# New step lists for four compute engines, without the dummy matmuls between the steps

## The edit

```diff
--- before.py
+++ after.py
@@ -1581,48 +1581,48 @@
 
 ORDER = {
     "tensor": (
-        "st:0 idle0:5 st:1 st:3 idle2:3 st:2 idle5:2 st:5 st:9 st:6:8 st:10 idle4:1 pc:0 pc:7 pc:1 pc:5 pc:12 "
-        "st:4 pc:19 pc:8 pc:20 pc:14:16 pc:26 pc:33 pc:21 pc:34 pc:28 pc:23 pc:40 pc:47 pc:31 pc:35 pc:22 pc:30 "
-        "pc:37 pc:54 pc:42 pc:55 pc:49 pc:44 pc:29 pc:56 pc:61 pc:36 pc:45 pc:51 pc:43 pc:63 pc:59 pc:58 pc:50 "
-        "pc:65 pc:70 pc:72 pc:77 pc:67 kv:0 pc:84 pc:79 pc:57 pc:73 pc:86 pc:64 pc:81 pc:91 pc:71 pc:98 pc:93 "
-        "pc:78 ec0:2 pc:87 ec0:4 pc:85 pc:100 pc:105 pc:92 pc:107 ec0:8 pc:101 pc:99 pc:114:115 ec0:10 pc:106 "
-        "pc:121 ec0:12 pc:109 pc:129 ec0:14:15 pc:137 ec0:16:18 idle0:4 ec0:20 ec1:2 kv:1 ec1:4 kv:2 idle2:2 "
-        "as0:0 ec1:8 as0:2 idle7:5 as0:4 ec1:10 as0:9 ec1:12 idle6:6 ao0:0 ec1:14:18 as0:14 ec1:20 as0:19 ao0:4 "
-        "ao0:2 idle5:4 ao0:8 as1:0 ao0:6 as1:2 ao0:12 ao0:10 as1:4 ao0:14 as1:9 ao0:16 idle0:4 ao1:0 as1:14 ao1:4 "
-        "idle0:1 mx0:0 ao1:2 as1:19 mx0:2 ao1:6 mg0:0 ao1:8 mg0:3 idle3:2 ao1:10 idle3:3 mg0:6 mx0:9 ao1:12 "
-        "mx0:10:11 mg0:9 ao1:14 mx0:14 mg0:12 mx0:13 ao1:16 mx0:16 mg0:15 mx0:17 mx0:19 mg0:18 mx0:20 mx0:23 "
-        "mg0:21 mx0:22 mx1:0 mg0:24 mx0:25:26 mx1:2 mx0:28:29 mg1:0 mg1:3 mx0:31:32 mg1:6 mg1:9 mx0:35 mg1:12 "
-        "mx1:9 mg1:15 mx1:10:11 mg1:18 mx1:13:14 mx1:17 mx1:16 mg1:21 mx1:19:20 mx1:23 mx1:22 mg1:24 mx1:25:26 "
-        "mx1:29 mx1:28 idle6:1 mx1:32 mx1:35 "
+        "st:0:1 st:3 st:2 st:9 st:5:8 st:10 pc:0 pc:7 pc:1 pc:5 pc:12 st:4 pc:19 pc:8 pc:20 pc:14:16 pc:26 pc:33 "
+        "pc:21 pc:34 pc:28 pc:23 pc:22 pc:40 pc:30 pc:47 pc:35 pc:42 pc:31 pc:54:55 pc:29 pc:37 pc:49 pc:56 "
+        "pc:36 pc:44 pc:51 pc:61 pc:45 pc:43 pc:63 pc:70 pc:58 pc:50 pc:59 pc:65 kv:0 pc:77 pc:84 pc:67 pc:57 "
+        "pc:72:73 pc:64 pc:79 pc:81 pc:86 pc:71 pc:91 pc:93 pc:78 pc:98 ec0:2 pc:87 pc:100 ec0:4 pc:85 pc:105 "
+        "pc:107 pc:92 ec0:8 pc:101 pc:99 pc:114:115 ec0:10 pc:106 ec0:12 pc:121 pc:109 pc:129 ec0:14:16 pc:137 "
+        "ec0:17:18 ec0:20 ec1:2 ec1:4 kv:1:2 as0:0 as0:2 ec1:8 as0:4 ec1:10 as0:9 ec1:12 ao0:0 ec1:14:18 as0:14 "
+        "ec1:20 ao0:2 ao0:4 as0:19 ao0:6 as1:0 ao0:8 as1:2 ao0:12 ao0:10 as1:4 ao0:14 as1:9 ao0:16 ao1:0 as1:14 "
+        "as1:19 mx0:0 ao1:4 ao1:2 mx0:2 mg0:0 mg0:3 ao1:8 ao1:6 mx0:9 ao1:12 ao1:10 mx0:11 mg0:6 mg0:9 mx0:13 "
+        "ao1:14 mx0:10 mx0:14 mx0:16 ao1:16 mg0:12 mg0:15 mx0:19 mx0:17 mx0:20 mg0:18 mx0:23 mx0:22 mx1:0 mg0:21 "
+        "mg0:24 mx0:25 mx1:2 mg1:0 mx0:28 mx0:26 mx0:29 mg1:3 mg1:6 mx0:32 mx0:31 mg1:9 mg1:12 mg1:15 mx1:9 "
+        "mg1:18 mg1:21 mx1:11 mx0:35 mx1:10 mx1:14 mx1:13 mx1:16:17 mg1:24 mx1:19:20 mx1:22:23 mx1:26 mx1:25 "
+        "mx1:28:29 mx1:32 mx1:35 "
     ),
     "scalar": (
-        "st:0:2 st:5 st:3:4 st:13 st:7 st:14 st:9 st:8 st:15:16 st:6 pc:5 pc:0 pc:7 st:11:12 pc:19 pc:16 pc:14 "
-        "st:10 pc:23 pc:21 pc:28 pc:31 pc:35 pc:30 pc:37 pc:42 pc:49 pc:44:45 pc:51 pc:56 pc:59 pc:58 pc:63 pc:70 "
-        "pc:65 pc:72 pc:77 pc:79 pc:73 pc:84 pc:86 pc:91 ec0:3 pc:93 pc:98 pc:87 ec0:6 pc:100 pc:105 pc:107 "
-        "pc:101 pc:114 pc:121 ec0:13 pc:115 pc:129 ec0:15:16 ec0:19 kv:0 tb:1 ec1:3 ec1:6 mw:0 as0:1 as0:3 mw:1:2 "
-        "as0:6 ec1:13 as0:7 mw:3 as0:11 tb:4 ec1:15:16 as0:12 ec1:19 as0:16 mw:4 as0:17 ao0:3 as1:1 as0:21 ao0:7 "
-        "as1:3 ao0:11 ao0:15 as1:6:7 as1:11:12 mx0:1 ao1:3 as1:16:17 ao1:7 mx0:5 as1:21 mg0:1 ao1:11 mg0:4 mg0:7 "
-        "mx0:10 mw:5 mg0:10 ao1:15 mg0:13 mg0:16 mg0:19 mg0:22 mx1:1 mg0:25 tb:5 mx1:5 mg1:1 mg1:4 mg1:7 mg1:10 "
-        "mx1:10 mg1:13 mg1:16 mg1:19 mg1:22 mg1:25 "
+        "st:0:2 st:5 st:3:4 st:13 st:7 st:14 st:9 st:8 st:15:16 st:10 st:6 pc:5 pc:0 st:11:12 pc:19 pc:7 kv:0 "
+        "pc:14 pc:16 pc:21 pc:23 pc:28 pc:30 pc:35 pc:31 pc:42 pc:37 pc:49 pc:56 pc:45 pc:44 pc:51 pc:58 pc:63 "
+        "pc:70 tb:1 pc:59 pc:77 pc:65 pc:72:73 pc:84 pc:79 pc:86 pc:93 pc:91 ec0:3 pc:98 pc:100 ec0:6 pc:87 "
+        "pc:107 pc:101 pc:105 pc:115 pc:114 pc:121 ec0:13 pc:129 ec0:15:16 ec0:19 ec1:3 ec1:6 as0:1 as0:3 mw:0:3 "
+        "as0:6 ec1:13 as0:7 as0:11 tb:4 ec1:15:16 as0:12 ec1:19 as0:16 ao0:3 as0:17 ao0:7 as1:1 as0:21 as1:3 "
+        "mw:4 ao0:11 ao0:15 as1:6:7 as1:11:12 mx0:1 ao1:3 as1:16 mx0:5 as1:17 as1:21 mg0:1 mg0:4 ao1:7 mx0:10 "
+        "ao1:11 mg0:7 ao1:15 mw:5 mg0:10 mg0:13 mg0:16 mg0:19 mx1:1 mg0:22 mg0:25 tb:5 mx1:5 mg1:1 mg1:4 mg1:7 "
+        "mg1:10 mg1:13 mx1:10 mg1:16 mg1:19 mg1:22 mg1:25 "
     ),
     "vector": (
-        "st:0:1 st:3 st:9 st:5:6 st:13 st:10 st:7:8 st:19:20 st:17:18 st:2 st:14 st:21 pc:0 st:22 st:4 pc:1 pc:12 "
-        "pc:7 st:11 pc:8 st:12 st:15:16 pc:20 pc:14 pc:26 pc:33 pc:21 pc:34 pc:15 pc:40 pc:28 pc:35 pc:47 pc:22 "
-        "pc:42 pc:54 st:23 pc:55 pc:49 pc:29 pc:56 pc:36 pc:61 pc:43 pc:63 pc:70 pc:67 pc:77 pc:50 kv:0 pc:57 "
-        "pc:64 pc:84 pc:81 ec0:0 pc:91 pc:71 ec0:1 pc:98 pc:78 ec0:5 pc:85 ec0:7 pc:105 pc:92 ec0:9 pc:112 ec0:23 "
-        "pc:99 ec0:11 pc:106 ec0:13 pc:109 ec0:17 pc:137 ec1:0:1 ec0:21 ec0:24 kv:1 ec1:5 ec0:22 ec1:7 kv:2 ec1:9 "
-        "ec1:23 as0:5 ec1:11 as0:10 as0:8 ec1:13 ao0:1 ec1:17 as0:13 as0:15 ec1:21 ec1:24 as0:20 ao0:5 ec1:22 "
-        "ao0:3 as0:21 ao0:9 as0:18 ao0:7 as0:23 ao0:13 ao0:11 as1:5 ao0:15 as1:10 ao0:16 ao0:18 ao1:1 as1:8 "
-        "ao0:17 as1:15 ao1:5 as1:13 mx0:3 ao1:3 as1:20 mx0:4 as1:21 as1:18 ao1:7 mx0:6 ao1:9 mx0:7 mg0:2 mx0:8 "
-        "as1:23 mg0:5 ao1:11 ao1:13 mx0:12 mg0:8 ao1:15 mg0:11 mx0:15 mg0:14 ao1:16 mx0:18 ao1:18 mx0:21 mg0:17 "
-        "ao1:17 mg0:20 mx0:24 mg0:23 mx0:27 mx1:3:4 mg0:26 mx0:30 mx1:6:7 mx0:33 mg1:2 mx1:8 mg1:5 mg1:8 mx1:12 "
-        "mx1:15 mg1:11 mx1:18 mg1:14 mx1:21 mg1:17 mg1:20 mx1:24 mg1:23 mx1:27 mg1:26 mx1:30 mx1:33 mx0:36 mx1:36 "
+        "st:0:1 st:3 st:5:6 st:9 st:13 st:10 st:7:8 st:19:20 st:17:18 st:2 st:14 st:21:22 pc:0 st:4 pc:1 pc:12 "
+        "st:11:12 pc:7:8 st:15:16 pc:20 pc:14 pc:26 pc:15 pc:21 pc:33:34 pc:28 pc:40 pc:47 pc:22 pc:35 pc:42 "
+        "pc:29 pc:49 pc:54 pc:36 pc:56 pc:55 pc:61 pc:43 pc:63 pc:70 pc:77 pc:50 pc:84 pc:67 kv:0 pc:57 pc:64 "
+        "pc:81 st:23 ec0:0 pc:71 pc:91 ec0:1 pc:98 pc:78 ec0:5 pc:85 ec0:7 pc:105 pc:92 ec0:9 ec0:23 pc:99 "
+        "pc:112 ec0:11 pc:106 ec0:13 pc:109 pc:137 ec0:17 ec1:0:1 ec0:21 ec0:24 ec1:5 ec0:22 kv:1 ec1:7 kv:2 "
+        "ec1:9 ec1:23 as0:5 ec1:11 as0:10 as0:8 ec1:13 ao0:1 ec1:17 as0:13 as0:15 ec1:21 ec1:24 ao0:3 ao0:5 "
+        "ec1:22 as0:20:21 as0:18 ao0:9 ao0:7 as0:23 ao0:13 ao0:11 as1:5 ao0:15 as1:10 ao0:16 ao0:18 ao1:1 ao0:17 "
+        "as1:15 as1:8 as1:13 ao1:5 as1:20 mx0:4 mx0:3 as1:21 mx0:6 ao1:3 mx0:7 as1:18 ao1:9 mx0:8 ao1:7 as1:23 "
+        "mg0:2 mg0:5 ao1:13 mx0:12 ao1:11 mg0:8 mx0:15 ao1:15 mg0:11 mx0:18 ao1:16 ao1:18 mg0:14 mx0:21 ao1:17 "
+        "mg0:17 mg0:20 mx0:24 mx1:3 mx0:27 mx1:4 mg0:23 mg0:26 mx0:30 mx1:6:7 mg1:2 mg1:5 mx1:8 mg1:8 mg1:11 "
+        "mx0:33 mx1:12 mx1:15 mg1:14 mg1:17 mx1:18 mx1:21 mg1:20 mx1:24 mx1:27 mg1:23 mg1:26 mx1:30 mx1:33 "
+        "mx0:36 mx1:36 "
     ),
     "gpsimd": (
-        "st:0 mx1:0 st:1 st:5 st:2 pc:7 pc:14 pc:21 pc:28 pc:35 st:6 pc:42 pc:49 pc:56 pc:63 pc:70 pc:77 kv:2 "
-        "pc:84 ec0:0 pc:91 kv:3 pc:98 kv:4 pc:105 kv:5 pc:112 kv:0 kv:6 ec0:12 kv:7:9 kv:1 ec1:0 ec0:21 mw:6 "
-        "mw:0:1 as0:8 ec1:12 mw:7 mx0:0 as0:13 as0:0 ec1:21 as0:18 as0:23 ao0:16 as1:8 as1:0 mw:2 as1:13 mw:3 "
-        "as1:18 as1:23 mw:4:5 ao1:16 "
+        "st:0 mx0:0 mx1:0 st:1 st:5 st:2 pc:7 pc:14 pc:21 st:6 pc:28 pc:35 pc:42 pc:49 pc:56 pc:63 pc:70 pc:77 "
+        "kv:2 pc:84 ec0:0 pc:91 pc:98 pc:105 pc:112 kv:3:5 ec0:12 kv:0 kv:6:9 kv:1 ec1:0 ec0:21 as0:8 ec1:12 "
+        "mw:0 as0:0 as0:13 ec1:21 as0:18 as0:23 ao0:16 as1:8 as1:13 mw:1:4 mw:6:7 as1:0 as1:18 as1:23 mw:5 "
+        "ao1:16 "
     ),
 }
```

## What the kernel has to compute

```python
# 1 perceiver attention: 16 heads of 64; queries from LN(x), keys and values from LN(ctx) and LN(LN(x))
attn = softmax(q @ k.T * 64 ** -0.5)            # 64 queries x 128 keys
x = x + (attn @ v) @ Wout
# 2 expert choice: each of 8 experts takes its 16 best tokens of a batch
probs = softmax(LN(x) @ choice_w.T)
G, I = top_k(probs.T, 16)
x = x + scatter_add(I, G * (silu(x_in @ w1) @ w2))
# 3 masked cross-attention on ctx: 16 heads of 8, softmax times group_prob
x = x + ((softmax(q @ k.T / sqrt(8) + neg) * group_prob) @ v) @ wo + bo
# 4 mixture: 16 experts of width 64, two per token, and a shared one of width 128
probs = softmax(LN(x) @ Wr); cw = top-2 weights
x = x + sum_e cw[e] * (silu(z @ Wg[e]) * (z @ Wu[e])) @ Wd[e] + (silu(z @ Sg) * (z @ Su)) @ Sd
```

## Where the time went without the edit

| what | before |
|---|---|
| median of 2 runs | 162.42 us (161.32 to 163.53) |
| profiled execution | 161.45 us |
| span of its cores | 158.4 to 159.5 us |
| granted TensorE clock | 0.995 to 1.000 |
| TensorE busy | 148.0 us, 93% of the span |
| VectorE, ScalarE, GpSimd busy | 103.3, 90.2, 46.9 us |
| chain that ended last | TensorE 64%, VectorE 11%, ScalarE 10%, issue 7%, DMA 5% |

### Its profile

The page is one execution under the profiler, slowest core; times in us unless marked ns, Lnnn a source line. Parts: engine busy times, 40 slices in busy tenths (PEclk is TensorE's granted clock), DMA queues, the critical chain, the costliest instruction groups (busy, mean ns, idle before and its releaser), DMA issues.

```text
span 159.2 us, 4684 instructions; the slowest of 8 cores (158.4 to 159.5 us)
## 1 busy us (share of the span) xinstructions
PE 148.0 (93%) x1462; PEld 118.2 (74%) x1462; DVE 103.3 (65%) x308; ACT 90.2 (57%) x323; POOL 46.9 (29%) x67
## 2 busy tenths in 40 slices
PE   5989999999999998899999788999998999999992
PEld 1358898999889796787997535774454758999982
DVE  1586898766731649587106786359769986877472
ACT  3045287587687727773365256977574973275320
POOL 1203222246233407449801160503106405100000
PEclk9999999999999999999999999999999999999999
DMA  4999994000000000000005940000000000000001
GB/s 98 196 311 321 320 320 165 0 4 0 4 0 0 8 0 2 4 0 4 0 4 176 281 125 0 6 0 0 4 0 2 0 2 4 0 2 4 0 0 66
DMA packets 3814, 9.69 MB, mean 61 GB/s; under 512 B 720, under 2 KB 1360, under 8 KB 3536
## 3 DMA queue, kind: packets, MB, share of 16 engines
q1 hardware_dynamic: 3792, 9.41, 20.0%
HBM read 9.15 MB, written 0.26 MB: 59 GB/s over the span
## 4 chain that ended last, share of the span: by engine, by line
PE 64%; DVE 11%; ACT 10%; issue 7%; DMA 5%; SPq 1%; DVEq 1%; POOL 0%; ACTq 0%; POOLq 0%
PE bank L401 8%; PE bank L335 8%; PE bank L1383 7%; PE bank L346 6%; PE bank L1452 5%; DMA wqk<-in_wqk 5%; ACT at_exp L1144 5%; PE bank L429 4%; PE bank L415 4%; PE bank L444 4%; PE bank L1112 2%; ACT pc_exp L487 2%; PE bank L812 2%; PE bank L1502 1%; DVE norm_z L176 1%
## 5 line engine op out<-in xcount | busy, mean ns | idle before, releaser
L487 ACT ACTIVATE pc_exp<-bank,pc_neg_max 128x128 f32<-128x128 f32 x64 | 22.7, 369 | 8.0 <-DVE pc_neg_max L605 8.0
L649 POOL TENSOR_TENSOR pc_probs<-pc_exp,pc_exp_rsum 128x512 f32<-128x512 f32 x16 | 16.7, 1043 | 31.9 <-DVE pc_exp_rsum L612 22.3
L401 PE MATMUL bank<-pc_kvT,pc_q 128*128 128x128 f32 x128 | 17.1, 278 | 0.2 <-issue 0.2
L401 PEld LDWEIGHTS bank<-pc_kvT,pc_q 128*128 128x128 f32 x128 | 15.6, 191 | 1.7 <-issue 1.6
L1144 ACT ACTIVATE at_exp<-bank,at_neg_max 128x64 f32<-128x64 f32 x48 | 13.2, 335 | 3.4 <-DVE at_neg_max L1156 3.4
L605 DVE TENSOR_REDUCE pc_neg_max<-bank 128x4 f32<-128x512 f32 x16 | 11.0, 685 | 6.3 <-ACT pc_exp L487 4.2
L522 DVE COPY pc_v<-bank 128x512 f32<-128x512 f32 x16 | 10.9, 681 | 4.9 <-PE bank L346 4.9
L1393 ACT ACTIVATE mg_silu<-bank 128x256 f32<-128x256 f32 x18 | 6.8, 384 | 12.3 <-PE bank L1383 7.6
L487 ACT ACTIVATION_READ_ACCUMULATOR pc_exp<-bank,pc_neg_max 128x1 f32 x64 | 13.2, 207 | 0.0
L498 ACT ACTIVATE pc_probsT<-bank 128x512 f32<-128x512 f32 x16 | 9.4, 604 | 5.0 <-PE bank L415 4.9
L812 PE MATMUL bank<-zero 128*128 128x512 bf16 x43 | 12.0, 391 | 0.0
(11 more groups left out here) (189 smaller groups left out, 383.4 us busy)
## 6 DMA issues: line engine op xcount, KB each, us to landing
w<-in_w SPq DMA_DIRECT2D x2, 1024.0 KB, 13.2
wqk<-in_wqk SPq DMA_DIRECT2D x4, 384.0 KB, 7.8
wg<-in_wg SPq DMA_DIRECT2D x1, 576.0 KB, 3.8
wu<-in_wu SPq DMA_DIRECT2D x1, 576.0 KB, 5.9
wd<-in_wd SPq DMA_DIRECT2D x1, 576.0 KB, 8.8
kv<-in_kv SPq DMA_DIRECT2D x2, 256.0 KB, 6.6
wv<-in_wv SPq DMA_DIRECT2D x1, 512.0 KB, 9.6
wout<-in_wout SPq DMA_DIRECT2D x1, 512.0 KB, 10.2
```

The costliest lines, as they stand in the source:

```text
L401: mm = pe.matmul(bank[c % 2][:, k * P:(k + 1) * P], self.q[:, b, h:h + 2, :], self.kvT[:, b, :], start=True, stop=True)
L487: e = act.activation(self.ex[i][:, k, :], bank[i][:, k * P:(k + 1) * P], ACT.Exp, bias=self.nmax[i][:, k:k + 1], scale=-1.0, accum_out=sel ...
L649: pool.tensor_tensor(self.pn[n % 2][:], self.ex[n % 2][:], self.rz[n % 2][:].unsqueeze(2).to_broadcast((P, 4, P)), ALU.mult).then_inc(self ...
```

## A guess before measuring

The prediction took TensorE to bound most of the kernel, with VectorE, ScalarE and TensorE handing work over in between. It summed 162.4 - 1.5 - 1.0 + 1.0 to about 161 us, range 158.3 to 165.0 us.

## Timing with the edit

Slower: a run takes 1.5% more time than it did.

| kernel | median | runs | ratio to the kernel before, 95% interval |
|---|---|---|---|
| before | 163.46 us (161.32 to 164.18) | 10 | |
| changed | 164.93 us (164.49 to 166.17) | 11 | 1.0154 [1.0099, 1.0209] |

What follows compares the result with a forecast made beforehand.

Steps and rivals of the forecast that it cites:

- The bound: TensorE busy 41.5 of 42 us from 16 to 58 us and nearly all the last 27; between, engines hand work over.
- The gain from the dummies' own time: Dummies' longest pieces on the chain of waits total 2.92 us; half is lost again, so about 1.5 us gained.
- The new order: Real matmuls fill gaps, above all between 86 and 128 us, query projection ahead of choice transpose; 1 us gained.
- The table load of ScalarE: The 1.28 us exponential table load falls after the last SiLU, ahead of the exponential VectorE awaits; 1 us charged.
- The way to the other side: TensorE idles about 5.9 to 8.2 us, then runs slowly, adding about 4 us: 165.5 us; slower by over 2%: 0.14.
- The rival: Low TensorE clock behind the warm-up, for some 4 us of work, giving 165.5 us; slower by over 2%: 0.14.
- the 0.14: Predicted chance that the changed kernel is slower by over 2%, beside 0.67 for within 2% and 0.19 for faster.

## Afterwards

### Why the prediction was wrong

The main cause, stated outright: the 43 dummy matmuls held TensorE's clock at its high rate of 2.4 GHz, and without them it falls to 1.2 GHz in up to three stretches of each core. With the dummies left out of the old lists and nothing else changed, the kernel took 166.63 us against 162.26 us, a ratio of 1.029. With the dummies put into the new lists it took 162.99 us, a ratio of 1.0005, and with 52 of them, nine more in two gaps that the new order opens, 159.8 us against 163.45 us, a ratio of 0.980. Without any, the changed kernel took 164.93 us against 163.46 us, a ratio of 1.0154.

The profiled launches show where the time goes. The fourth and last group of matmuls that fold Wq and Wk has the same steps ahead of it in every list, so it divides the span of each core (us; the median of eight cores in brackets):

| kernel | last fold of the start begins at | rest of the span |
|---|---|---|
| before | 14.4 to 15.7 (14.9) | 143.3 to 144.2 (143.9) |
| old lists, no dummies | 15.6 to 19.2 (17.0) | 145.7 to 146.0 (145.8), all with a dip at 92 to 106 us |
| changed | 14.9 to 18.1 (16.8) | 143.4 to 144.3 on five cores, 145.1 to 145.5 on the three with a dip at 92 to 100 us |
| new lists, 11 dummies at the start | 14.8 to 19.4 (15.3) | 143.4 to 144.2 on three cores, 145.1 to 146.9 on the five with a dip around 92 to 106 us |
| new lists, 43 dummies | 14.7 to 18.2 (15.4) | 142.7 on two cores, 143.2 to 144.3 on the six with a dip at 120 to 136 us |
| new lists, 52 dummies | 14.2 to 18.0 (15.1) | 142.7 to 142.8 on all eight |

All cores of the third and fourth row have a dip at 120 to 136 us too. One launch of each kernel stands behind the table, and a part of the spread at the start is when the weights land. By it the start costs the median core of the changed kernel 1.8 us, the dip of the clock at 92 to 100 us costs a core that has it about 1 us (1.9 us in the old lists without dummies, 145.8 against 143.9), and the dip at 120 to 136 us costs 0.5 to 1.6 us.

- **The bound.** The prediction held that TensorE is full at 16 to 58 us and nearly so in the last 27 us, and that engines hand work to each other between. The first is right: in the kernel before it was busy 41.46 of 42 us. From 133 to 160 us it was busy 22.95 of 27 us, less than nearly all. What it costs to lose the high rate shows in the stretches between: twelve gate-and-up matmuls took 2.90 us at 128.5 us of the changed kernel and take 1.43 us at the high rate.
- **The gain from the dummies' own time.** The prediction read 2.92 us of dummies off the chain and booked half, 1.5 us, as a gain. This is the step that failed, in its sign: taking the dummies out alone cost 4.4 us, since the sum held no term for the clock that they kept up. A dummy's place on the chain says how long it delays the next step. It does not say what clock the next step would have without it.
- **The new order.** The prediction estimated 1 us of gain. Cores that kept a full clock had a median span of 157.8 us with the new order and 43 dummies, and 158.8 us in the kernel before. Behind the start it is 142.7 us against 143.9 us. The size was right, and the loss of clock is larger than it. Which filled gaps the gain comes from was not tried.
- **The table load of ScalarE.** The prediction charged 1 us for the 1.28 us load moving to just before an exponential. It did move there, at 90.42 us, but the copies of the next stage started at 92.09 and 93.38 us, against 92.27 and 93.56 us before. The new order had put the query projection ahead of the transpose that waits for this exponential. What the exponential feeds is late, though: the matmuls on the chosen tokens' positions wait 0.56 us on five of the eight cores, and did not wait on seven of eight before. So the 1 us is too much by the traces, and the term lies between nothing and about 0.6 us; the load's place alone wasn't tried.
- **The way to the other side.** The prediction named the clock as its strongest rival: idle time behind the warm-up, some 4 us of work at the low rate, 165.5 us (161 plus 4 gives 165.0). It gave slower than 2% a chance of 0.14. The changed kernel measured 164.93 us, a loss of 1.5% that is clear of noise and lies in the class within 2%. The rival had the mechanism, but only for the start. The start is one of three stretches: in the profiled launch all eight cores have matmuls at the low rate behind 8 us (on four of them the clock's column shows it), three dip at 92 to 100 us, and all eight between 120 and 136 us. Putting back the 11 start dummies alone brought 164.02 us against 162.26 us of the kernel before, a ratio of 1.011, with the later dips left. That the rival's time is near the measured one is in part luck, as it left out two of the three stretches, and the sum it starts from has a gain for the dummies that did not come.
- **Why the risk was held too small.** The prediction gives no reason for the 0.14. The windows of the kernel before, up to 150 us, show a clock of 1.00, and that was what the dummies bought. With them, TensorE was busy 7.36 of the 8 us from 92 to 100 us; 2.70 us of that was dummies.
- **The size at stake.** The sum came to 161.0 us, a gain of 0.9% on the 162.42 us known then. The range ended at 165.0 us and held the median of 164.93 us by 0.07 us, which is luck; the direction was wrong.

The page TensorE: Matmul & The Clock Gate of the Trainium skill describes, under "A second HAM failure mode: psum-queue depth-cycling", a kernel whose TensorE idles shortly and often between groups of matmuls and whose clock swings between its two levels. The trace agrees that short waits can go with a falling clock: the longest single wait from 92 to 136 us on core 7 was 1.84 us, and the clock fell twice in that time.

What stays open is how the three stretches add up in the time of the slowest core. The dips differ from core to core in one launch, and the 11 dummies of the start moved the time by less than the intervals resolve.

### What to carry to other kernels

Before dummy work on TensorE is removed, subtract it from the busy time of each window: where what is left has many waits, the clock may be what the dummies pay for, and a granted clock of 1.00 in the profile with them says nothing about the clock without them. The waits alone don't decide it, so the removal has to be tried by itself: with the dummies left out of the old lists one core was busy 6.28 of the 8 us from 120 us at a clock of 1.00, and 5.32 of the 8 us from 92 us at 0.63. A reordering opens gaps in other places, so dummies have to be placed anew for it: here 43 in their old places gave 1.0005, and with nine more in the new gaps it was 0.980. With several cores look at the clock and span of each one, since a core that was spared shows what the order is worth and the slowest shows the time.

### What the runs showed of the hardware that was not expected

- Waits below 2 us were enough to lose the high rate, but not on every core. On core 7 of the changed kernel the gate-and-up matmuls right behind a wait of 1.84 us ran at 0.41 us in place of 0.28 us; TensorE had been busy 5.60 of the 8 us from 120 us. On core 1 the matmuls behind the same wait of 1.84 us ran at 0.28 us, and the low rate came behind the next one, of 1.91 us.
- The same program in the same launch dips on some cores and not on others: 158.3 us on core 3 at a mean clock of 0.988, and 162.9 us on core 7 at 0.946.
- The granted clock in the windows is 1.00 from 0 to 8 us, though the nine warm-up dummies there took 634 ns by the median and the dummies of the kernel before took 379 ns once warm. On core 0 of the changed kernel the column reads 1.00 up to 16 us while a projection matmul takes 0.41 us, against 0.28 us at the high rate. There the durations tell the rate, and the column doesn't.
